# Two-layer cross-attention and expert kernel on eight cores: query and key weights multiplied in layer 0, values folded in the first shift's wait, and layer 0's up products from split halves

## The chip, the cores and the metric

The kernel runs on the 8 cores of one Trainium2 chip. Each core takes 128 of the 1024 tokens and all of the context and weights; the cores exchange nothing. The metric is device time in microseconds of the slowest core, as a median of runs. The engines are named as in the profile: PE (matrix products), ACT, DVE, POOL (GpSimd) and SP, whose queue issues all DMAs.

## The reference

```python
def _L0_xattn_ref(x1, x2, W, b):        # linear in the token and in the context's mean
    part1 = jnp.einsum('bld,ed->ble', x1, W1)
    part2 = jnp.einsum('bld,ed->be', x2, W2) / x2.shape[1]
    return part1 + part2[:, None, :] + b
...
    # _L0_ffn_ref: 8 experts, 512 wide, the token keeps the one with the highest gate
    h = jax.nn.gelu(jnp.einsum('td,edf->etf', x, w1) + b1[:, None, :], approximate=False)
    y = jnp.einsum('etf,efd->etd', h, w2) + b2[:, None, :]
...
    # _L1_xattn_ref: 16 heads of 64 over 6404 keys
    Q = _proj(input_Q, Wq, bq)
    K = _proj(input_K, Wk, bk)
    V = _proj(input_V, Wv, bv)
    scores = jnp.einsum('bhqd,bhkd->bhqk', Q, K) / np.sqrt(DK).astype(np.float32)
    attn = jax.nn.softmax(scores, axis=-1)
    context = jnp.einsum('bhqk,bhkd->bhqd', attn, V)
...
    x = x + _L0_xattn_ref(_layernorm(x, axis=-1), ctx_1024, ...)
    x = x + _L0_ffn_ref(_layernorm(x, axis=-1), ...)
    x = x + _L1_xattn_ref(_layernorm(x, axis=-1), ctx_1024, ctx_1024, ...)
    x = x + _L1_ffn_ref(_layernorm(x, axis=-1), ...)   # 9 gated experts of 512
```

## The kernel before

The program is a row of blocks, and a block ends when every engine has done its part of it: all five then pass a barrier (its branch has the line L306 between layer 0 and the attention).

**Layer 0** (`layer0_block`). SP queues every load in one fixed order: the transposed context `ctxT` in 8 pieces, small biases, the experts' `up` and `down` weights in 4 parts each, `wqT`, `wk` and three head biases, `wo` and `wv`, then the context again by tiles (`ctx_tiles`, 8 pieces). ACT makes the f16 high part of each piece of `ctxT`, DVE sums it, POOL subtracts to get the low part (L343). After the linear layer comes the second layer norm (`ln1`), the router, and 8 experts: PE multiplies f32 `up` weights (L415), ACT takes the gelu (L379), PE multiplies `down` (L426), DVE adds with the gate. POOL ends its part with the spread value bias (L346) and with two casts of context tiles (L351), which wait for `ctx_tiles`. Warming products of a constant (`keep_warm`, L122) fill waits of PE.

**Attention** (`attention_block`). The heads' projections are folded so that context is never projected: for a pair of heads PE makes the query (`query`, L603), ACT adds its bias, PE multiplies it by the key weights (`key_query`, L609, L612), ACT and DVE split the result in `q_h` and `q_l` (L789, L879). `fold_values` (L594) multiplies `wv` by `wo`, and `value_bias_out` (L618) makes the value bias's share of the output, both ahead of the first scores. Then come 8 groups (a group is a pair of heads) of 13 steps. The index t counts steps: step t multiplies 4 key tiles by the queries (`scores`: L634, L635, L638), ACT copies them to a ring slot (L741, L749), DVE keeps the running maximum (L891, L902). When a group's 13 steps are through, `last_maximum` (L913) folds the maximum, PE turns it, DVE makes the shift, PE spreads it (L675). From then on DVE subtracts it from step t-15 (L944), ACT takes the exponential of step t-16 (L759), POOL splits it (L857), and PE weighs the context with it (`weigh`: L659 to L661), for the first time after the scores of t=19. In the first group the queries of pair t are made inside step t, for t of 1 to 7; the stretch from t=13 to t=19 is the first shift's wait, in which there is nothing to weigh yet. A score bank is free again when its maximum is taken, two steps later. Layer 1's experts follow in a last block.

## Time and profile before

| what | value |
|---|---|
| median of 3 runs | 386.3 us (386.22 to 386.5) |
| the profiled execution | 386.57 us |
| its span, slowest core (core 7) | 384.8 us |
| spans of the eight cores | 379.2 to 384.8 us |
| busy on core 7: PE, DVE, ACT, POOL | 350.3, 301.6, 261.5, 240.8 us |

The profile is of one execution; times in it count from the first instruction of the core. The 1.8 us between span and execution lie around the span. Each engine's timeline is a list of merged rows: start, length, engine, line, operation and, in brackets, the idle time ahead and what ended it.

### The profile page before, as it was taken

The numbers are of one execution on the slowest core, as the hardware profiler recorded it, in microseconds if no ns is written. First come the engines' busy times: TensorE is split into PE (matmuls) and PEld (weight loads), VectorE is DVE, ScalarE is ACT, GpSimd is POOL, SyncE is SP. The second block draws the span as 40 slices with busy tenths as digits, with TensorE's granted clock in tenths as the row PEclk, the third lists the DMA queues.
The fourth block names the chain that finished last, engine by engine and source line by source line (L and its number), as shares of the span: only waits on it lengthen the run. The fifth ranks groups of instructions, "written<-read, shape, count | busy, mean of one in ns | idle before, by whom it ended". The sixth has DMA issues, their size and how long they took to land. (4 is left out here: it accounts for less than half of the span.)

```text
span 384.8 us, 10384 instructions; the slowest of 8 cores (379.2 to 384.8 us)
## 1 busy us (share of the span) xinstructions
PE 350.3 (91%) x4439; PEld 325.6 (85%) x4439; DVE 301.6 (78%) x412; ACT 261.5 (68%) x352; POOL 240.8 (63%) x156
## 2 busy tenths in 40 slices
PE   1289499987999999999999999999999999798997
PEld 1279487766999989989999999999999999698987
DVE  3762227889999989898989989898999989981553
ACT  3655267767878878786778778777868785982311
POOL 2650589005766767787788787766757677975500
PEclk9999889999999999999999999999999999989999
DMA  7999800600000000000000000000000006600000
GB/s 172 293 324 294 285 13 2 247 0 2 3 2 2 2 3 2 2 2 2 3 2 2 2 2 3 2 2 3 2 2 2 2 2 226 269 2 2 3 2 9
DMA packets 5727, 21.02 MB, mean 55 GB/s; under 512 B 1305, under 2 KB 1714, under 8 KB 5298
## 3 DMA queue, kind: packets, MB, share of 16 engines
q1 hardware_dynamic: 5682, 20.36, 16.3%
q8 instruction: 35, 0.57, 0.6%
q14 instruction: 10, 0.08, 0.1%
HBM read 20.30 MB, written 0.07 MB: 53 GB/s over the span
## 5 line engine op out<-in xcount | busy, mean ns | idle before, releaser
L857 POOL TENSOR_TENSOR score_ring<-score_ring 128x1024 f16<-128x1024 f32 (+1 forms) x100 | 186.0, 1864 | 86.9 <-ACT score_ring L759 86.6
L659 PE MATMUL pv<-ctx_h,score_ring 128*128 128x129 f16 x816 | 144.1, 221 | 0.4 <-POOL score_ring L857 0.3
L661 PE MATMUL pv<-ctx_h,score_ring 128*128 128x129 f16 x816 | 144.1, 220 | 0.0
L660 PE MATMUL pv<-ctx_l,score_ring 128*128 128x128 f16 x816 | 144.0, 219 | 0.0
L944 DVE TENSOR_TENSOR score_ring<-score_ring,side 128x1024 f32<-128x1024 f32 (+1 forms) x104 | 123.0, 1190 | 0.5 <-PE side L675 0.5
L749 ACT ACTIVATE score_ring<-scores 128x1024 f32<-128x1024 f32 (+1 forms) x91 | 91.7, 1007 | 42.4 <-issue 27.3
L759 ACT ACTIVATE score_ring<-score_ring 128x1024 f32<-128x1024 f32 (+1 forms) x104 | 107.2, 1036 | 15.8 <-DVE score_ring L944 14.8
L634 PE MATMUL scores<-region 128*128 128x256 f16 x408 | 111.3, 273 | 3.7 <-DVE running_max L902 2.5
L638 PE MATMUL scores<-region 128*128 128x256 f16 x408 | 111.2, 273 | 0.0
L635 PE MATMUL scores<-region 128*128 128x256 f16 x408 | 111.2, 273 | 0.0
L902 DVE TENSOR_TENSOR running_max<-scores,running_max 128x1024 f32<-128x1024 f32 x77 | 94.1, 1222 | 19.0 <-ACT score_ring L749 16.8
L660 PEld LDWEIGHTS pv<-ctx_l,score_ring 128*128 128x128 bf16 x816 | 80.4, 99 | 0.9
L659 PEld LDWEIGHTS pv<-ctx_h,score_ring 128*128 128x128 bf16 x816 | 80.0, 98 | 1.5 <-ACT score_ring L759 0.5
L661 PEld LDWEIGHTS pv<-ctx_h,score_ring 128*128 128x128 f16 x816 | 79.8, 98 | 0.0
L634 PEld LDWEIGHTS scores<-region 128*128 128x128 f16 x408 | 40.5, 99 | 9.3 <-DVE running_max L902 4.2
L638 PEld LDWEIGHTS scores<-region 128*128 128x128 f16 x408 | 39.9, 98 | 4.6
L635 PEld LDWEIGHTS scores<-region 128*128 128x128 f16 x408 | 39.9, 98 | 3.6
L343 POOL TENSOR_TENSOR region<-score_ring,region 128x896 f16<-128x896 f32 (+2 forms) x8 | 13.6, 1731 | 13.5 <-DVE region L153 7.7
L891 DVE TENSOR_TENSOR running_max<-scores,running_max 128x512 f32<-128x512 f32 x22 | 15.0, 691 | 4.1 <-ACT score_ring L741 4.1
L741 ACT ACTIVATE score_ring<-scores 128x512 f32<-128x512 f32 (+1 forms) x26 | 15.2, 589 | 3.0 <-PE scores L638 2.3
L1102 ACT ACTIVATE score_ring<-up_ps 128x512 f32<-128x512 f32 x9 | 5.4, 597 | 14.9 <-PE up_ps L1074 14.9
L1012 POOL TENSOR_TENSOR region<-region 128x512 f16<-128x512 f32 x9 | 9.1, 1043 | 8.5 <-DVE xT L153 8.5
(183 smaller groups left out, 366.7 us busy)
## 6 DMA issues: line engine op xcount, KB each, us to landing
ctx_raw<-in_up SPq DMA_DIRECT2D x1, 2304.0 KB, 8.8
region<-in_gate SPq DMA_DIRECT2D x1, 2304.0 KB, 10.9
region<-in_down SPq DMA_DIRECT2D x1, 2304.0 KB, 15.2
score_ring<-in_ctxT SPq DMA_DIRECT2D x5, 448.0 KB, 7.0
score_ring<-in_up SPq DMA_DIRECT2D x4, 512.0 KB, 13.4
score_ring<-in_down SPq DMA_DIRECT2D x4, 512.0 KB, 14.5
ctx_raw<-in_ctx_tiles SPq DMA_DIRECT2D x5, 384.0 KB, 15.0
ctx_raw<-in_ctx_tiles SPq DMA_DIRECT2D x3, 448.0 KB, 15.5
```

The source lines that it names most:

```text
L634: nc.tensor.matmul(out, ops.ctxT_h[:, keys], ops.q_h[:, q], start=True, stop=False)
L635: nc.tensor.matmul(out, ops.ctxT_l[:, keys], ops.q_h[:, q], start=False, stop=False)
L638: last = nc.tensor.matmul(out, ops.ctxT_h[:, keys], ops.q_l[:, q], start=False, stop=True)
L659: nc.tensor.matmul(out, high(t)[:, p], ops.ctx_h[:, tile, 0:AUG], start=begin, stop=False, skip_group_check=True)
L660: nc.tensor.matmul(out[:, 0:D], high(t)[:, p], ops.ctx_l[:, tile, :], start=False, stop=False, skip_group_check=True)
L661: last = nc.tensor.matmul(out, low(t)[:, p], ops.ctx_h[:, tile, 0:AUG], start=False, stop=end, skip_group_check=True)
L741: nc.scalar.activation(slot(t)[:, i * BANK:i * BANK + w], bank(u)[:, 0:w], ACT.Copy).then_inc(evacuated, 1)
L749: nc.scalar.activation(slot(t)[:, 0:w], score_ps[t % 2][:, 0:w], ACT.Copy).then_inc(evacuated, units_of(s))
L759: nc.scalar.activation(slot(t)[:, 0:w], slot(t)[:, 0:w], ACT.Exp, scale=EXP_SCALE).then_inc(exp_done, 1)
L857: nc.gpsimd.tensor_tensor(low(t)[:, 0:w], slot(t)[:, 0:w], high(t)[:, 0:w], ALU.subtract).then_inc(rest_done, 1)
L902: nc.vector.tensor_tensor(running, scores, running, ALU.max).then_inc(max_done, units_of(s))
L944: nc.vector.tensor_tensor(by_tile, by_tile, spread(g).unsqueeze(1).to_broadcast([P, n, ROWS]), ALU.subtract).then_inc(shift_done, 1)
```

## The change

The queries change their algebra. For each head `wq` and `wk` are multiplied once, in layer 0 (`multiply`, 16 products of 64 rows by 129 columns, the 129th column being the key's bias), into `key_query`; ACT copies them out of PSUM (`take_product`). A pair's query is then two products of `key_query` by the normed tokens, and ACT and DVE add the key's bias while they split. The pairs are made at t = 1, 3, 5, 7, 9, 10 and 11. For this `wq`, `wk` and one joint tensor of biases are loaded ahead of the experts' weights, and `wo`, `wv` behind the context tiles.

In layer 0 each `up` product becomes three f16/bf16 products, of the upper halves of the f32 weights (read in place) and of their rests, which POOL subtracts (`up_rest`, 8 of 512 columns). The tokens are split as well. The remaining four low parts of `ctxT` are put between the rests. Value bias and context casts leave layer 0 for the attention. `fold_values` goes to t=14 and t=16, and `value_bias_out` to t=15. The layer norm's epsilon goes from an instruction of DVE into ACT's square root, in all four norms.

```diff
@@ FirstLoads.go_on
-        for dst, s, done in [(self.b1[:], src["b1"], self.b_loaded),
-                             (self.b2[:], src["b2"], self.b_loaded)]:
-            sp.dma_start(dst, s).then_inc(done, 16)
+        self.aw.load_queries(sp)
+        sp.dma_start(self.b2[:], src["b2"]).then_inc(self.b2_loaded, 16)
         for i in range(EXPERT_PARTS):
...
-        self.aw.load_queries(sp)
-        self.aw.load_values(sp)
...
+        self.aw.load_values(sp)
@@ layer0_block, gpsimd
-            for i in range(PIECES):
-                if i == LOW_EARLY:
-                    pool.wait_ge(ln1.ready, 1)
...
-            for i in CTX_HIGH_EARLY:
-                pool.wait_ge(first.ctx_loaded[i], 16)
-                nc.gpsimd.tensor_copy(ops.ctx_h[:, tile_piece(i), 0:D], first.ctx[:, tile_piece(i), :]).then_inc(first.ctx_high, 1)
+            def up_rest(e):
+                w = slice(e * FF, (e + 1) * FF)
+                if e % part == 0:
+                    pool.wait_ge(first.up_loaded[e // part], 16)
+                nc.gpsimd.tensor_tensor(up_low[:, w], first.up[:, w], up_high[:, w], ALU.subtract).then_inc(up_rests, 1)
+
+            for i in range(LOW_EARLY):
+                context_low(i)
+            set_pairs()
+            pool.wait_ge(ln1.normed, 1)
+            for e in range(E):
+                up_rest(e)
+                if e % 2:
+                    context_low(LOW_EARLY + e // 2)
@@ layer0_block, scalar
             ln1.scalar(act)
+            for third in range(2):
+                take_product(third)
             act.wait_ge(shifted, 1)
             nc.scalar.activation(ex[:], ex[:], ACT.Exp).then_inc(exped, 1)
 
             nc.scalar.activation(ops.table_warmer[:], ones[:, 0:1], ACT.Gelu)
-            act.wait_ge(first.b_loaded, 32)
+            take_product(2)
+            act.wait_ge(first.aw.biases_loaded, 16)
@@ layer0_block, tensor
-            keep_warm(nc, b2_ps, ones16, 22)
+            keep_warm(nc, b2_ps, ones16, 10)
+            pe.wait_ge(first.aw.queries_loaded, 32)
+            multiply(0)
+            multiply(1)
             ln1.tensor(pe)
-            keep_warm(nc, b2_ps, ones16, 5)
...
+            multiply(2)
+            pe.wait_ge(high_ready, 1)
...
+                pe.wait_ge(up_rests, e + 1)
                 for f in range(FC):
                     w = slice(e * FF + f * P, e * FF + (f + 1) * P)
-                    last = nc.tensor.matmul(up_ps[e % 2][:, f * TOK:(f + 1) * TOK], first.up[:, w], xT1[:], start=True, stop=True)
+                    out = up_ps[e % 2][:, f * TOK:(f + 1) * TOK]
+                    nc.tensor.matmul(out, up_high[:, w], x_h, start=True, stop=False)
+                    nc.tensor.matmul(out, up_low[:, w], x_h, start=False, stop=False)
+                    if e == 0:
+                        pe.wait_ge(low_ready, 1)
+                    last = nc.tensor.matmul(out, up_high[:, w], x_l, start=False, stop=True)
...
             up(0)
+            pe.wait_ge(router_ready, 1)
+            pe.wait_ge(ln1.ready, 1)
+            nc.tensor.matmul(router_ps[:, 256:256 + E], xT1[:], router[:], start=True, stop=True).then_inc(logits_done, 1)
             up(1)
@@ attention_block, tensor, ahead of the steps
-            pe.wait_ge(aw.values_loaded, 32)
-            for pair in range(4):
-                fold_values(pair)
-            keep_warm(nc, pv_ps, ones16, 16)
+            pe.wait_ge(ops.pairs_set, 2)
+            make_key_bias(0)
+            keep_warm(nc, pv_ps, ones16, 4)
             ln2.tensor(pe)
-            fold_values(4)
             keep_warm(nc, pv_ps, ones16, 6)
...
             query(0)
-            for pair in range(5, PAIRS):
-                fold_values(pair)
-            key_query(0)
-            value_bias_out()
-            pe.wait_ge(fold_taken, 4)
+            make_key_bias(1)
@@ attention_block, the steps and their table
-        QUERY_AT = range(1, PAIRS)
+        QUERY_AT = {1: 1, 3: 2, 5: 3, 7: 4, 9: 5, 10: 6, 11: 7}
+        QUERY_BK_AT = 2
+
+        FOLD_AT, VALUE_BIAS_AT = {STEPS + 1: 0, STEPS + 3: 1}, STEPS + 2
@@ attention_block, vector: the split of a query
-                nc.vector.tensor_tensor(by_head(ops.q_l), heads_of(p), by_head(ops.q_h), ALU.subtract).then_inc(q_low, 1)
+                for i in range(2):
+                    cut = slice((2 * p + i) * TOK, (2 * p + i + 1) * TOK)
+                    last = nc.vector.scalar_tensor_tensor(out=ops.q_l[:, cut], in0=query_ps(p)[:, i * TOK:(i + 1) * TOK],
+                                                          scalar=key_bias[:, 2 * p + i:2 * p + i + 1], in1=ops.q_h[:, cut],
+                                                          op0=ALU.add, op1=ALU.subtract)
```

On POOL, from the low parts of the context in layer 0 over the barrier (the two branches) into the attention, before (`region` holds the parts of `ctxT`, `ctx_raw` the loaded context tiles):

```order
L343 TENSOR_TENSOR region<-score_ring,region 128x896 x5
L343 TENSOR_TENSOR region<-score_ring,region 128x768
L343 TENSOR_TENSOR region<-score_ring,region 128x640 x2
L346 TENSOR_TENSOR score_ring<-ones,bv 128x1024
L351 CAST ctx_h<-ctx_raw 128x6x128 x2
L306 UNCONDITIONAL_BRANCH
L830 UNCONDITIONAL_BRANCH
L832 MEMSET bk_pairs 128x16
```

and now, from the four early parts on (L380 is `up_rest`):

```order
L373 TENSOR_TENSOR region<-score_ring,region 128x896 x4
L366 COPY bq_pairs<-biases 64x8 x2
L368 TENSOR_TENSOR bq_bk<-biases 64x8 x2
L380 TENSOR_TENSOR score_ring<-score_ring 128x512 x2
L373 TENSOR_TENSOR region<-score_ring,region 128x896
L380 TENSOR_TENSOR score_ring<-score_ring 128x512 x2
L373 TENSOR_TENSOR region<-score_ring,region 128x768
L380 TENSOR_TENSOR score_ring<-score_ring 128x512 x2
L373 TENSOR_TENSOR region<-score_ring,region 128x640
L380 TENSOR_TENSOR score_ring<-score_ring 128x512 x2
L373 TENSOR_TENSOR region<-score_ring,region 128x640
L310 UNCONDITIONAL_BRANCH
```

Nothing that reads `ctx_raw` is left ahead of the barrier; eight rests have come in, two ahead of each of the last four low parts.

On PE, from the barrier to the first scores, before (`pv` and `side` are PSUM tiles):

```order
L589 UNCONDITIONAL_BRANCH
L594 MATMUL scores<-score_ring 128x128 x8
L122 MATMUL pv<-ones 128x128 x16
L161 MATMUL side<-ident,scaled 128x128
L594 MATMUL scores<-score_ring 128x128 x2
L122 MATMUL pv<-ones 128x128 x6
L603 MATMUL pv<-xT,wqT 128x128
L594 MATMUL scores<-score_ring 128x128 x6
L609 MATMUL pv<-region,wk 128x128 x2
L612 MATMUL pv<-bk_pairs,region 128x2
L618 MATMUL side<-score_ring 128x128 x8
L634 MATMUL scores<-region 128x256
```

and now (L687 is `make_key_bias`, L695 `query`, L724 the first of `scores`):

```order
L672 UNCONDITIONAL_BRANCH
L687 MATMUL pv<-bq_pairs,score_ring 128x2 x4
L124 MATMUL pv<-ones 128x128 x4
L163 MATMUL side<-ident,scaled 128x128
L124 MATMUL pv<-ones 128x128 x6
L695 MATMUL side<-region,key_query 128x128 x2
L687 MATMUL side<-bq_pairs,score_ring 128x2 x4
L724 MATMUL scores<-region 128x256
```

The sixteen folding products and the eight of the value bias are gone from here.

On PE at t=15 and t=16, now: the last products of the scores of t=15, then the value bias (L708), the spread shift (L766) and the scores of t=16; before, L675 with the spread shift stood directly between the two steps' scores.

```order
L728 MATMUL scores<-region 128x256
L708 MATMUL pv<-score_ring 128x128 x8
L766 MATMUL side<-diagonal,ones 128x256
L724 MATMUL scores<-region 128x256
L725 MATMUL scores<-region 128x256
L728 MATMUL scores<-region 128x256
```

The spread shift, for which DVE waits, is now queued behind eight products.

## Rows read from the trace of the kernel before

**Rows 1.** Spans and mean granted clock of two of the eight cores.

```profile
core 5: 379.2 us, clock 0.995
...
core 7: 384.8 us, clock 0.987
```

**Rows 2.** PE's timeline on core 5: the first product that weighs the context.

```profile
88.11 0.22 PE L659 MATMUL pv<-ctx_h,score_ring 128*128 128x129 f16 x1
```

**Rows 3.** The same on core 7: the first such product and the fourth.

```profile
93.53 0.22 PE L659 MATMUL pv<-ctx_h,score_ring 128*128 128x129 f16 x1
...
93.70 0.22 PE L659 MATMUL pv<-ctx_h,score_ring 128*128 128x129 f16 x1
```

**Rows 4.** POOL's timeline, core 7: low parts, last casts of layer 0, barrier passed.

```profile
23.57 6.20 POOL L343 TENSOR_TENSOR region<-score_ring,region 128x896 f16<-128x896 f32 x4 [7.74 <-DVE region L153]
...
43.85 1.75 POOL L351 CAST ctx_h<-ctx_raw 128x768 f16<-128x768 f32 x2 [3.20 <-DMA ctx_raw<-in_ctx_tiles]
45.91 0.11 POOL L832 MEMSET bk_pairs<- 128x16 f32 x1 [0.31 <-POOLq L306]
```

**Rows 5.** PE's timeline, core 7: up products of two experts, then attention's head.

```profile
33.70 1.06 PE L415 MATMUL up_ps<-region,score_ring 128*128 128x128 f32 x8
...
35.49 1.06 PE L415 MATMUL up_ps<-region,score_ring 128*128 128x128 f32 x8
...
45.94 2.08 PE L594 MATMUL scores<-score_ring 64*128 64x128 f32 x16 [4.88 <-PEq L306]
...
51.65 0.94 PE L594 MATMUL scores<-score_ring 64*128 64x128 f32 x12
...
52.98 2.03 PE L618 MATMUL side<-score_ring 128*128 128x128 f32 x16
54.85 0.27 PE L634 MATMUL scores<-region 128*128 128x256 f16 x1
```

**Rows 6.** ACT's timeline, core 7: first gelus of layer 0, and its last instruction there.

```profile
26.12 2.16 ACT L379 ACTIVATE running_max<-up_ps,b 128x128 f32<-128x128 f32 x8
...
40.88 0.20 ACT L382 ACTIVATE table_warmer<-ones 128x1 f32<-128x1 f32 x1
```

**Rows 7.** Page, costliest groups: the nine subtractions of 512 columns on POOL.

```profile
L1012 POOL TENSOR_TENSOR region<-region 128x512 f16<-128x512 f32 x9 | 9.1, 1043 | 8.5 <-DVE xT L153 8.5
```

**Rows 8.** SP's timeline, core 7: issue of the first part of the down weights.

```profile
9.86 0.56 SPq L284 DMA_DIRECT2D score_ring<-in_down  x1
```

**Rows 9.** DMA issues at 9.8 to 9.9 us: KB, us from issue to landing.

```profile
score_ring<-in_down SPq DMA_DIRECT2D x1, 512.0 KB, 11.6
```

**Rows 10.** The same for the key weights, issued at 15.1 us.

```profile
wk<-in_wk SPq DMA_DIRECT2D x1, 512.0 KB, 18.3
```

**Rows 11.** DVE's timeline, core 7: a query's split, maxima, first subtraction, layer 1's norm.

```profile
59.18 0.42 DVE L879 TENSOR_TENSOR region<-side,region 128x256 f16<-128x256 f32 x1
...
74.63 5.28 DVE L891 TENSOR_TENSOR running_max<-scores,running_max 128x512 f32<-128x512 f32 x8 [0.40 <-ACT score_ring L741]
80.15 0.70 DVE L913 TENSOR_TENSOR side<-scores,running_max 128x512 f32<-128x512 f32 x1 [0.24 <-ACT score_ring L741]
...
87.55 1.21 DVE L944 TENSOR_TENSOR score_ring<-score_ring,side 128x1024 f32<-128x1024 f32 x1
...
357.78 0.29 DVE L138 BATCH_NORM_STATS2 ln_stats<-x 128x6 f32<-128x128 f32 x1 [0.98 <-PEq L523]
...
359.71 0.29 DVE L150 CAST xT_h<-turn_ps 128x128 f16<-128x128 f32 x1 [0.42 <-PE turn_ps L161]
```

**Rows 12.** PE's timeline, core 7: first product of the scores of t=15 and of t=17.

```profile
83.71 0.28 PE L634 MATMUL scores<-region 128*128 128x256 f16 x1 [1.07 <-DVE running_max L899]
...
87.69 0.28 PE L634 MATMUL scores<-region 128*128 128x256 f16 x1 [0.58 <-DVE running_max L902]
```

**Rows 13.** Windows of 1 us, core 7: us, busy of five engines, PEclk, DMA share, GB/s.

```profile
44.00:45.00 1.00, 0.00 (x0) 0.00 (x0) 0.00 (x0) 0.00 (x0) 0.91 (x2) 0.69 0.79 302
```

**Rows 14.** The same on core 3, two us after PE had begun the attention.

```profile
45.00:46.00 1.00, 1.00 (x11) 0.78 (x9) 0.25 (x1) 0.31 (x1) 1.00 (x3) 0.50 0.42 171
```

More of the change, by code:

```diff
@@ L54 @@
 AUG_W = D + 2
+WK_W = D + 1
 PIECES = 8
@@ L156, in scalar @@
         act.wait_ge(self.var_ready, 1)
[L157 removed]
+        self.nc.scalar.activation(self.std[:], self.mv[:, 1:2], ACT.Sqrt, bias=self.eps[:]).then_inc(self.rooted, 1)
     def tensor(self, pe):
@@ L311, in layer0_block @@
         spare = lambda i: ops.query[:, i * TOK:(i + 1) * TOK]
+        x_h, x_l = (spare(3).bitcast(FP16)[:, i * TOK:(i + 1) * TOK] for i in range(2))
+        up_halves = lambda dt, i: first.up.bitcast(dt).rearrange("p (n two) -> p n two", two=2)[:, :, i]
+        up_high, up_low = up_halves(BF16, 1), up_halves(FP16, 0)
         sums, mean, mean_rows = sb("ctx_sums", [P, PIECES]), sb("ctx_mean", [P, 1]), spare(0)
@@ L385, in _, with multiply @@
         def _(pe):
+            def multiply(third):
+                pairs = third_of(third)
+                for pair in pairs:
+                    for i in range(2):
+                        cut = slice((pair - pairs[0]) * WK_W, (pair - pairs[0] + 1) * WK_W)
+                        done = nc.tensor.matmul(product_ps[third][i][:, cut], first.aw.wq[head_rows(i), pair_cols(2 * pair)],
+                                                first.aw.wk[head_rows(i), pair * WK_W:(pair + 1) * WK_W], start=True, stop=True)
+                        if pair == pairs[-1]:
+                            done.then_inc(multiplied[i], 1)
             ln0.tensor(pe)
@@ L472, in _ @@
             link(nc.vector.tensor_tensor(x[:], x[:], linear_ps[:, 0:D], ALU.add))
-            ln1.vector(dve, link)
+            ln1.vector(dve, link, split=(x_h, high_ready, x_l, low_ready))
             dve.wait_ge(logits_done, 1)
@@ L605, in key_query, with fold_values @@
-            def key_query(p):
-                pe.wait_ge(query_ready, p + 1)
-                for i in range(2):
-                    at = (head_rows(i), cols_of(p))
-                    nc.tensor.matmul(query_ps(p)[:, i * BANK:i * BANK + TOK], aw.wk[head_rows(i), pair_cols(2 * p)], ops.query[at], start=True, stop=True)
-                if p == 0:
-                    pe.wait_ge(bk_spread, 2)
-                nc.tensor.matmul(query_ps(p)[:, BANK + TOK:BANK + TOK + 2], ops.query[:, cols_of(p)], bk_pairs[:, 2 * p:2 * p + 2],
-                                 start=True, stop=True).then_inc(keyed, 1)
+            def fold_values(half):
+                if half:
+                    pe.wait_ge(fold_taken, 2)
+                for pair in range(4 * half, 4 * half + 4):
+                    for i in range(2):
+                        at = (head_rows(i), pair_cols(2 * pair))
+                        done = nc.tensor.matmul(fold_ps[i][:, pair % 4 * D:(pair % 4 + 1) * D], aw.wv[at], aw.wo[at], start=True, stop=True)
+                        if pair % 4 == 3:
+                            done.then_inc(folded_values[i], 1)
@@ new lines, in make_key_bias, with query @@
+            def make_key_bias(half):
+                for p in range(half * PAIRS // 2, (half + 1) * PAIRS // 2):
+                    heads = slice(2 * p % (HEADS // 2), 2 * p % (HEADS // 2) + 2)
+                    done = nc.tensor.matmul(key_bias_ps(half)[:, heads], aw.wk[:, p * WK_W:p * WK_W + D], ops.bq_pairs[:, 2 * p:2 * p + 2],
+                                            start=True, stop=True)
+                done.then_inc(key_bias_full, 1)
+            def query(p):
+                if p >= 3:
+                    pe.wait_ge(q_low, p - 1)
+                for i in range(2):
+                    done = nc.tensor.matmul(query_ps(p)[:, i * TOK:(i + 1) * TOK], key_query[:, head_product(2 * p + i)], xT, start=True, stop=True)
+                done.then_inc(query_full, 1)
```

267 lines of the change are left out of this document (155 added, 112 removed).

## The prediction

> **What bounds the kernel now.** I read four views. The spans of the cores first: core 7 is slowest with 384.8 us, core 5 fastest with 379.2 [rows 1]. Then PE's timeline on both for the first product that weighs the context: 88.11 us on core 5, 93.53 on core 7 [rows 2, 3]. From there to the end core 5 takes 291.1 us and core 7 takes 291.3. So all of the 5.6 us between them arose ahead of the first weighing, and what comes behind it takes its time whatever the start was. Nothing in that long part is changed but one small instruction, so the question is only when the first weighing starts.
>
> The timelines up to there show three losses. PE stands still for 4.88 us ahead of the attention [rows 5], though ACT, the last of the others, is done at 41.08 [rows 6]: POOL waits 3.20 us for the context tiles, ends its casts at 45.60 and passes the barrier 0.31 later [rows 4]. From the barrier to the first scores go 8.9 us (45.94 to 54.85), with 2.03 for the value bias alone [rows 5]. The first group's 12 steps to its last maximum take 25.3 us (54.85 to 80.15), while eight half-step maxima without queries take 5.28, so 1.32 a step [rows 5, 11].
>
> **Part by part: the exit from layer 0.** The casts and the value bias leave, so POOL no longer waits there for context tiles. Its new work: 8 rests at 1.04 us [rows 7] and the late low parts, together 6.2 [rows 4], are 14.5 us. It may start when ln1 is normed and the joint biases are set, by my estimate at 23.1 (some half us ahead of the 23.57 of the old late parts), and ends at 37.6.
>
> Before `ln1`, PE now multiplies `wq` by `wk`. `wk` sits in the queue where the first part of `down` was, which landed at 9.86 + 11.6 = 21.5 [rows 8, 9]. That is when PE's shortened warming ends, so it hardly waits. The 12 records at 51.65 are 6 products of 64 rows, so one costs 0.94/6, less its tail, 0.13 us; at the lower clock 0.26, as the eight at 45.94 show [rows 5]. Twelve take 1.6, so the norm's transpose slips by about 0.4. Then the split of the tokens, four more products (0.5), the first rest (24.2) and the first expert's 12 products stand ahead of the router: 12 at (93.70-93.53)/3 = 0.057 are 0.7 us [rows 3]. The router comes 1.4 later, and two copies out of PSUM on ACT, of 0.35 each (a gelu of 128 columns is 0.27 [rows 6]), add 0.7. The first gelu moves from 26.1 [rows 6] to 28.2.
>
> After that an expert cost 35.49-33.70 = 1.79 us, half of it the up products [rows 5]; now it is 0.69 + 0.89 = 1.58. POOL's mean, 14.5/8 = 1.8 with its low parts, is slower than that but starts five us earlier: I find each rest ready about 1 us ahead of its use. Seven periods give back 1.4. ACT so ends near 41.1, as before, and POOL does not matter. Exit at 41.4 in place of 45.9: **-4.5 us**.
>
> Bounds: at best POOL and ACT allow 40.6 (another 0.8 off). At worst each rest comes when POOL's order allows, but a load is late by a us: +1.
>
> One rule speaks against it. DVE's router chain is stretched when POOL works beside it, and POOL now works without a pause. The Trainium skill says so in "SBUF — State Buffer", section "Who interferes with whom": a DVE instruction with two SBUF inputs and a GpSimd instruction that reads SBUF block each other for the whole instruction. By that rule the three such steps of the chain could each wait out a low part, and the gates would come up to 2 us later. By my sum the gates are needed only at 30, when PE turns them, so the price from rows is at most one pair of rests, 2 x 1.04, less 1 us of slack: +1.
>
> **From the exit to the scores.** Layer 1 has the same norm in the clean: 359.71-357.78 = 1.93 from its start to the copy behind the transpose [rows 11], less 0.2 for the epsilon's instruction. Add the copy 0.3, two f32 products at 0.22 (half of 1.79 over four [rows 5]), ACT's two copies with bias 0.65 (two of 0.27 and latency), DVE's two subtractions 0.6. The one of 256 columns took 0.42 [rows 11], so two are between 0.42 and 0.84. That is 3.9 in place of 8.9: **-5.0 us**, between 4.5 and 5.2. The folding products and the value bias are gone from here, and their cover is paid below.
>
> **The first group.** Of the 25.3 us, 12 steps at 1.32 are 15.8 and the lead of the first copy and maximum some 1.4; so each of the seven queries cost 1.15, in PE's chain of two products with ACT between. Now DVE bounds a step with a query: 1.32 + 0.6; PE needs 12 products of 256 columns at twice 0.057, 1.35, and 0.44. Twelve steps are 15.8, seven queries 4.2, the one copy of the keys' bias sums 0.15, the lead 1.4: 21.6 against 25.3. **-3.7 us**. If PE and DVE alternate badly, a step pair has no slack and a query costs 0.2 more each (-2.3); if the queries hide in the pairs (one in two steps), -4.5.
>
> **The first shift's wait.** 16 folding products (2.1 us at 0.13), 8 of the value bias (2.03 [rows 5]), four ACT copies of 0.55 and one addition of 0.29 on DVE come in. At t=14 PE had 1.07 us idle [rows 12]: the first half hides. At t=15 the value bias delays the spread shift from about 85.1 (83.71 + 1.35) to about 87.0; DVE subtracts only at 87.55 [rows 11], so it hides, but the scores of t=16 start 1.4 later. At t=16 the second half covers the 0.58 us idle ahead of t=17 [rows 12] and half a us more. Two ACT copies then push the exponential of t=17 and the maximum of t=18. Following the chain (max frees a bank two steps on, ACT copies it, DVE takes it), the scores of t=20 start 1.4 later, and from the first weighing PE never waits: **+1.4 us**. Nearest bounds: 0.3 (the addition alone) and 2.3 (the whole of the work that isn't in PE's idle time). POOL's casts, subtractions and spread of the bias end near 65, six us ahead of t=15.
>
> **The last norm** saves 0.2. **Sum:** -4.5 -5.0 -3.7 +1.4 -0.2 = -12.0 us on core 7. The profiled execution took 386.6, so 374.6; this is 0.3 over the median, hence 374.3. The slowest of eight takes the worst loads and clock of eight: core 7's excess over the others is mostly the context wait that now falls away, so another core will be last. I keep 0.7 back: **375.0 us**.
>
> **The rivals.**
>
> *The clock drops around the barrier.* On core 7 it went to the lower of the two levels within 4.9 idle us [rows 5, 13]; on core 3 it stood at 0.50 while PE had been busy for two us after a shorter wait [rows 14]. Now the last warming product is near 40.7, and until 45.3 PE works only in scraps. A low stretch like these (3 to 7 us) doubles the 1.35 us of PE a step; DVE's bound of 1.6 hides a fifth: +1.5 to +3.3 us, so 376.5 to 378.3. Likewise if it drops in the 2 us gap before the first gelu. For it: eight cores draw. Against: core 5 waited too and lost nothing visible. 26 in 100.
>
> *The loads come late.* `wk` took 18.3 us from its issue [rows 10]. If that is a latency rather than a place in the queue, it lands at 8.3 + 18.3 = 26.6, PE stands 5 us ahead of `ln1`, and the same delay meets every part: 380. Against it, parts landed in their order. The Trainium skill, "DMA: Bandwidth & Descriptors", section "Queues, rings and completion order", lets a later DMA's data finish ahead of an earlier one's, so order alone promises nothing. 10 in 100.
>
> *The wait at the shift hides all or costs double.* 373.5 or 376; in the forecast's own range.
>
> *Slower than before.* One mechanism: the clock goes low at the barrier and stays there, since PE's products of the first group leave it pauses at DVE's pace. Each us at the low level costs at most half a us; to lose 11.3 us it must last 22.6 us, through the whole first group. The longest low stretch before lasted about seven. It would then be 387 to 390. 2 in 100. A further 2 in 100 for no difference, were loads and clock to come together.
>
> **How the numbers follow.** The forecast has 60 in 100, with its own range 373.0 to 376.5, from the bounds above taken two at a time. Clock 26, loads 10, none or slower 4. To leave out no more than 20, the range runs from 372.5 to 379.5. A measurement of this kernel tells 0.2% (0.8 us) from no change. Faster by over 0.2%: 0.96, within: 0.02, slower: 0.02.
>
> **What would show it.** POOL's first context cast behind the barrier, the barrier at 41 to 42 on every core, first scores less than 4 us later, last maximum of the first group near 67, first weighing near 82, and again 291 us from there to the end. PE's idle time ahead of `multiply` under 1 us, and none ahead of an up product put down to POOL. I am wrong if the clock shows 0.50 inside the first group, if the first gelu comes after 30, or if the stretch behind the first weighing isn't 291 us.

## The result and the profile after

The changed kernel takes **380.3 us** (380.05 to 380.76, four runs) against 386.3 (385.41 to 386.5, four runs) beside it: 0.985 of the time, interval 0.983 to 0.987. A second measurement gives 380.2 and 0.985. The forecast was 375.0, its range ended at 379.5. So the sign was right, and 5.3 of the 11.3 us forecast did not come. The four first experiments below ran while the chip held all cores at a granted clock of 0.81 for long stretches (the kernel before took 410.9 us there), so of them only where the clock fell to 0.50, ahead of 96 us, is read.

The spans and the mean granted clock of the eight cores, to be held against [rows 1]:

```profile
core 0: 377.6 us, clock 0.982
core 1: 374.4 us, clock 0.986
core 2: 375.4 us, clock 0.986
core 3: 377.7 us, clock 0.982
core 4: 371.1 us, clock 1.000
core 5: 373.3 us, clock 0.995
core 6: 377.4 us, clock 0.982
core 7: 378.0 us, clock 0.982
```

The order of the spans is the order of the clocks. Core 4, whose clock never fell, has 371.1 us, less than my sum for core 7 (384.8 - 12.0 = 372.8). Core 7 has 378.0. The first products that weigh the context, core 7 first, then core 4 (they answer to [rows 2, 3]; the line is now L750):

```profile
86.81 0.22 PE L750 MATMUL pv<-ctx_h,score_ring 128*128 128x129 f16 x1
```

```profile
80.99 0.22 PE L750 MATMUL pv<-ctx_h,score_ring 128*128 128x129 f16 x1
```

From there to the end go 291.2 us on core 7 and 290.1 on core 4. The reading that nearly all lies ahead of the first weighing still holds: 5.8 of the 6.9 us between the two cores arose there. The other 1.1 us go with one more stretch at 0.50 on core 7, in the windows from 331 to 333 us, which core 4 does not have; core 7 had the like before the change, in the windows from 338 to 341. PE's timeline shows where the 5.8 us arose. First layer 0, PE's first `down` product (L493) on core 7, then on core 4; the bracket is the idle time ahead:

```profile
29.15 1.27 PE L493 MATMUL down_ps<-score_ring,running_max 128*128 128x128 f32 x7 [2.49 <-ACT running_max L426]
```

```profile
27.73 1.06 PE L493 MATMUL down_ps<-score_ring,running_max 128*128 128x128 f32 x7 [2.35 <-ACT running_max L426]
```

PE stands still for some 2.4 us between the second up product and the first down product on both, since ACT's chain stands in the way: exponential, table load of the gelu, two copies out of PSUM, first gelu. ACT on core 7:

```profile
26.47 0.21 ACT L414 ACTIVATE ex<-ex 128x8 f32<-128x8 f32 x1
26.70 1.28 ACT L416 ACT_TABLE_LOAD   x1
28.00 0.20 ACT L416 ACTIVATE table_warmer<-ones 128x1 f32<-128x1 f32 x1
28.10 0.37 ACT L397 ACTIVATE key_query<-linear_ps 128x258 f32<-128x258 f32 x1
28.37 0.38 ACT L397 ACTIVATE key_query<-b_ps 128x258 f32<-128x258 f32 x1
28.64 2.18 ACT L426 ACTIVATE running_max<-up_ps,biases 128x128 f32<-128x128 f32 x8
```

Behind this wait core 7 loses the clock, and once more in the attention's head. Its busy time by stretches of 1 us; the column behind POOL is the granted clock, 0.50 being 1.2 GHz and 1.00 being 2.4 GHz:

```profile
28.00:29.00 1.00, 0.00 (x0) 0.00 (x0) 0.86 (x3) 1.00 (x5) 1.00 (x2) 1.00 0.85 209
29.00:30.00 1.00, 0.85 (x7) 0.88 (x7) 0.00 (x0) 1.00 (x6) 1.00 (x1) 0.91 0.96 242
30.00:31.00 1.00, 1.00 (x9) 0.94 (x9) 0.26 (x1) 0.82 (x4) 0.51 (x1) 0.50 0.98 336
...
32.00:33.00 1.00, 1.00 (x7) 1.00 (x7) 0.28 (x1) 0.99 (x4) 1.00 (x2) 0.50 1.05 377
...
46.00:47.00 1.00, 0.95 (x10) 0.77 (x11) 0.29 (x1) 0.69 (x2) 1.00 (x2) 0.94 0.57 232
47.00:48.00 1.00, 1.00 (x7) 1.00 (x6) 0.00 (x0) 0.36 (x2) 1.00 (x2) 0.50 0.43 176
...
52.00:53.00 1.00, 1.00 (x7) 0.69 (x6) 0.66 (x1) 0.32 (x2) 1.00 (x2) 0.50 0.00 0
53.00:54.00 1.00, 1.00 (x8) 0.80 (x7) 0.41 (x2) 0.59 (x1) 1.00 (x1) 0.65 0.00 0
```

Six of the eight cores show such a stretch in layer 0, of 3 to 7 us, and six one around the barrier and the first steps, of 3 to 7 us. PE's head of the attention on core 7 answers to [rows 5]; L687 are the key bias sums, products of two columns:

```profile
44.34 1.02 PE L687 MATMUL pv<-bq_pairs,score_ring 128*128 128x2 f32 x8 [0.54 <-PEq L310]
45.23 0.38 PE L124 MATMUL pv<-ones 128*128 128x128 bf16 x4
45.89 0.33 PE L163 MATMUL side<-ident,scaled 128*128 128x128 f32 x1 [0.27 <-DVE scaled L145]
46.05 0.50 PE L124 MATMUL pv<-ones 128*128 128x128 bf16 x6
46.60 1.00 PE L695 MATMUL side<-region,key_query 128*128 128x128 f32 x4
47.39 1.71 PE L687 MATMUL side<-bq_pairs,score_ring 128*128 128x2 f32 x8
48.96 0.37 PE L724 MATMUL scores<-region 128*128 128x256 f16 x1
```

The wait ahead of the attention is 0.54 us now, not 4.88. The row at 47.39 takes 1.71 us where the same row on core 4 takes 0.95. Then the last maxima of the first group, core 7 and core 4:

```profile
72.23 0.70 DVE L1010 TENSOR_TENSOR side<-scores,running_max 128x512 f32<-128x512 f32 x1 [0.17 <-ACT score_ring L833]
```

```profile
66.40 0.70 DVE L1010 TENSOR_TENSOR side<-scores,running_max 128x512 f32<-128x512 f32 x1 [0.17 <-ACT score_ring L833]
```

The table puts these moments together (all in us; "forecast" is the sum's own value for core 7). The barrier is taken at POOL's first row behind it, at 44.30 on core 7 and 41.27 on core 4, which is 0.04 us ahead of PE's first product there.

| stretch | before, core 7 | forecast | core 4 | core 7 |
|---|---|---|---|---|
| first gelu | 26.12 | 28.2 | 27.21 | 28.64 |
| first gelu to barrier | 19.8 | 13.2 | 14.06 | 15.66 |
| barrier to first scores | 8.9 | 3.9 | 3.73 | 4.66 |
| first scores to last maximum | 25.3 | 21.6 | 21.40 | 23.27 |
| last maximum to first weighing | 13.38 | 14.8 | 14.59 | 14.58 |
| first weighing to the end | 291.3 | 291 | 290.1 | 291.2 |

### The profile page after: what moved, and what is told of

Its sections match the earlier page's. It is cut to its first block and busy times, and to the rows that moved or that the text cites. A ratio compares the mean times of both kernels' runs of the same rounds, so it can differ in the third digit from the quotient of the medians.

```text
span 378.0 us, 10464 instructions; the slowest of 8 cores (371.1 to 378.0 us)
## 1 busy us (share of the span) xinstructions
PE 349.7 (93%) x4457; PEld 327.2 (87%) x4457; DVE 299.8 (79%) x414; ACT 262.8 (70%) x358; POOL 249.0 (66%) x167
## 5 line engine op out<-in xcount | busy, mean ns | idle before, releaser
L750 PE MATMUL pv<-ctx_h,score_ring 128*128 128x129 f16 x816 | 144.3, 221 | 0.4 <-POOL score_ring L942 0.3
L841 ACT ACTIVATE score_ring<-scores 128x1024 f32<-128x1024 f32 (+1 forms) x91 | 91.7, 1008 | 43.1 <-issue 27.3
L851 ACT ACTIVATE score_ring<-score_ring 128x1024 f32<-128x1024 f32 (+1 forms) x104 | 107.3, 1037 | 15.1 <-DVE score_ring L1041 14.1
L724 PE MATMUL scores<-region 128*128 128x256 f16 x408 | 112.4, 276 | 1.4 <-DVE running_max L999 1.3
L750 PEld LDWEIGHTS pv<-ctx_h,score_ring 128*128 128x128 bf16 x816 | 80.0, 98 | 1.5 <-ACT score_ring L851 0.5
L724 PEld LDWEIGHTS scores<-region 128*128 128x128 f16 x408 | 40.6, 99 | 7.1 <-DVE running_max L999 2.6
## 6 DMA issues: line engine op xcount, KB each, us to landing
region<-in_gate SPq DMA_DIRECT2D x1, 2304.0 KB, 11.3
```

Source lines behind the costliest of these rows:

```text
L724: nc.tensor.matmul(out, ops.ctxT_h[:, keys], ops.q_h[:, q], start=True, stop=False)
L750: nc.tensor.matmul(out, high(t)[:, p], ops.ctx_h[:, tile, 0:AUG], start=begin, stop=False, skip_group_check=True)
L841: nc.scalar.activation(slot(t)[:, 0:w], score_ps[t % 2][:, 0:w], ACT.Copy).then_inc(evacuated, units_of(s))
L851: nc.scalar.activation(slot(t)[:, 0:w], slot(t)[:, 0:w], ACT.Exp, scale=EXP_SCALE).then_inc(exp_done, 1)
```

## The experiments

The theory: two stretches at the lower clock, each with its own cause, cost core 7 the difference between the last two columns: 1.6 + 0.9 + 1.9 = 4.4 us. (Of the 5.8 us the rest, 1.4, is the later first gelu.) The rivals: the slow cores are late from loads or from PE's queue, and the clock is only seen beside it; or the second stretch follows from the first. In the results, "in layer 0" and "in the head" say on how many of the eight cores the profile shows 0.50 from 26 to 36 us and from 42 to 54 us.

**Filling the waits.** Three kernels keep PE busy with warming products: in layer 0's wait, in the attention's head (where the second sum of the key bias goes to t=5 for it), and in both.

```diff
@@ layer 0, tensor
             up(1)
+            keep_warm(nc, turn_ps, ones16, 40)
             down(0)
@@ attention, tensor
             make_key_bias(0)
-            keep_warm(nc, pv_ps, ones16, 4)
+            keep_warm(nc, pv_ps, ones16, 8)
...
             query(0)
-            make_key_bias(1)
+            keep_warm(nc, pv_ps, ones16, 14)
```

A fourth lets ACT take the last two copies ahead of the exponential, which was meant to shorten PE's wait instead of filling it.

```diff
-            for third in range(2):
+            for third in range(3):
                 take_product(third)
...
-            take_product(2)
             act.wait_ge(first.aw.biases_loaded, 16)
```

> Changed kernel plus 40 warming products (about 2.2 us) in PE's 2.4 us gap of layer 0, between the second up product and the first down product. Theory A (the clock fell in this gap on six cores, at 27 to 30 us, and the low stretch costs core 7 three us of the exit): granted clock 1.00 through layer 0, barrier on core 7 at about 41.3 instead of 44.3, and the time 377.3 or a little under. If the warming is not finished when the gelu comes, up to 0.2 lost. Rival B (the exit is late because of late weight loads and POOL's rests, the clock is only a symptom): barrier stays at 44, time 380.3.

> Changed kernel with the head of the attention kept denser: 8 warming products instead of 4 ahead of the norm's transpose, 14 in place of the second four products of two columns, which go to t=5. Theory A (a second low stretch of 6.8 us, from about 2.6 us behind the barrier into the first group, costs 0.9 us ahead of the scores and 1.9 in the group): no value of 0.50 from 43 to 54 us, first scores 3.7 behind the barrier, last maximum 21.4 behind them, the time 377.5. Rival B (DVE and ACT pace the head and the group, PE's clock hidden): 380.3 or up to 0.5 more for the two-column products inside the group.

> Both fillings together. Theory A: both low stretches away, core 7 like core 4 of the changed kernel's profile (first weighing at 81, span 371 to 372.5), the time 374.3 to 375, so the gains add: 3.0 and 2.8. Rival B: 380.3. Rival C (a budget: with one stretch away the other only moves): 377 to 378, and a low stretch somewhere ahead of 60 us on most cores.

> Changed kernel with ACT's last two copies of the multiplied weights ahead of the exponential instead of ahead of the first gelu; nothing else. ACT has 0.65 us idle ahead of the exponential on core 4, none on core 7. First gelu 0.6 earlier, PE's gap 1.8 instead of 2.4 us. Theory A (the gap's length decides on the clock): the low stretch in layer 0 becomes rarer, time 377 to 379.5. Without an effect on the clock: 379.7, by the 0.6 alone. Rival B (loads bound layer 0): 380.3.

They took 406.4, 406.2, 405.8 and 405.5 us beside 410.9. The theory is read from their traces. With the first wait filled no core shows 0.50 in layer 0, and six still do in the head; with the head filled one does in the head and five in layer 0; with both filled none shows it anywhere ahead of 96 us. The early copies leave it on seven of eight in layer 0, but they did not do what was expected of them: PE's wait was still 2.13 to 2.47 us, not 1.8, since the exponential now came later on ACT. So this kernel does not tell whether a shorter wait would have kept the clock. Then the first three once more on another chip, with the changed kernel itself:

> The changed kernel once more, beside the three edits below on the same chip. All theories: 380.3 us as in its first measurement (ratio 0.985), with the granted clock at 0.50 for 2 to 3 us around 29 to 32 and for 4 to 7 us around 46 to 53 on most cores.

> Only the wait of PE between the second up product and the first down product is filled with 40 warming products. Theory (two stretches at the lower clock, each priced apart): the 0.50 in layer 0 goes, the barrier comes at 41.5 to 42.5 on every core in place of 43.5 to 44.3, and the time falls by the 2 to 3 us that core 7's layer 0 lost against core 4's: 377.3 to 378.3. The stretch behind the barrier stays. Rival (layer 0 of core 7 is late from its loads and copies, and the clock is only seen beside it): the barrier stays near 44 and the time near 380. Rival (the second stretch is a consequence of the first): both go, 375.

> Only the attention's head is changed: 8 warming products in place of 4 ahead of the norm's transpose, and 14 behind query 0 where the second key bias stood, which goes to t=5. Theory: the 0.50 behind the barrier goes on nearly all cores, barrier to first scores is 3.8 where core 7 took 4.66, first scores to last maximum 21.5 where it took 23.3; the stretch in layer 0 stays, and the time is about 380.3 - 2.8 = 377.5. Rival (DVE bounds the group and the clock there costs nothing): group stays at 23, time 380.

> Both of these edits together. Theory: the two losses add, no 0.50 before 96 us, all eight cores start weighing at 81 to 82.5, and the time is 380.3 - 5.6 = 374.7, from 374 to 375.5. Rival (one loss contains the other, or the slowest core is late from something else): 377 to 378, no better than the better of the two alone.

| kernel | us (lowest to highest) | ratio to before | in layer 0 | in the head |
|---|---|---|---|---|
| changed | 380.2 (378.9 to 380.2) | 0.985 (0.980 to 0.990) | 4 | 5 |
| first wait filled | 378.2 (377.4 to 378.7) | 0.980 (0.976 to 0.983) | 0 | 7 |
| head filled | 379.5 (378.7 to 380.2) | 0.982 (0.978 to 0.987) | 6 | 3 |
| both | 376.9 (376.7 to 377.1) | 0.976 (0.973 to 0.980) | 0 | 2 |

The first edit takes away its own stretch on all cores and leaves the other, so the second does not follow from the first. The second edit thins out its own, from six and five cores of eight to one and three, and leaves the one in layer 0. In layer 0 the stretch from first gelu to barrier is 14.1 us on all but two of the cores at the full clock (14.4 on these), and 15.4 to 15.7 on those with a low stretch (17.0 on core 2 of the changed kernel, whose stretch was the longest): the 1.6 us as expected, and the rival that only loads are late is refuted.

The price in the head and the group rests on the cores compared in the traces: the head's edit alone came to 379.5 us where 377.5 was expected, not told apart from the changed kernel. And both edits together give 3.3 us, not 5.6. One reason is the edit itself: with the second key bias at t=5 the first group takes 22.2 us where it took 21.4 on cores at the full clock. PE on core 6 of this kernel, the slowest, in layer 0's wait:

```profile
26.89 2.40 PE L124 MATMUL turn_ps<-ones 128*128 128x128 bf16 x40
29.54 0.68 PE L493 MATMUL down_ps<-score_ring,running_max 128*128 128x128 f32 x4 [0.26 <-ACT running_max L426]
```

The other reason stands in the first of these rows. This core reaches its wait late: its first gelu is at 29.0 where the fastest core has it at 27.3.

**The thin products.** Two kernels take all of the key bias sums out of the head and make them in layer 0's wait, behind 10 warming products; the head then has 24 and 14 warming products. The second of them also drops the 10 warming products ahead of the first `multiply`.

```diff
             up(1)
+            keep_warm(nc, turn_ps, ones16, 10)
+            pe.wait_ge(ops.pairs_set, 2)
+            for p in range(PAIRS):
+                done = nc.tensor.matmul(turn_ps[:, 384 + 2 * p:386 + 2 * p], first.aw.wk[:, p * WK_W:p * WK_W + D], ...)
+            done.then_inc(bias_sums, 1)
             down(0)
@@ the second kernel
-            keep_warm(nc, b2_ps, ones16, 10)
             pe.wait_ge(first.aw.queries_loaded, 32)
             multiply(0)
```

> From the changed kernel: the key bias sums (8 products of two columns, f32, some 1.8 us of PE) are made in layer 0, in the wait between the second up product and the first down product behind 10 warming products, and copied by DVE in layer 0; in the attention's head warming products (24 and 14) stand in their place. Theory: the group is back at 21.4 (it is 22.2 with the second sum at t=5), barrier to scores 3.7, the head keeps the clock on all cores, and if two-column products keep the clock up in layer 0 as well, all weigh by 80.5 to 82.8: 376.0. Rival (PE busy with two-column products counts for little for the clock, as in the head of the changed kernel): 0.50 in layer 0 on most cores, +1.6 us there: 377 to 378.

> The same, and the 10 warming products ahead of the first multiply are gone. They and the multiply run at half rate on most cores (10 in 1.27 us). Theory (the late first gelu, 27.7 on the mean of cores and 29 on the slowest, comes from PE's queue ahead of the norm's transpose): multiply and first gelu come 0.6 to 1.2 us earlier, time 375. Rival (wq and wk have not landed by then, or the clock stays low longer without the warming): first gelu unchanged or later, time equal or worse.

They take 376.8 us (376.2 to 377.2; ratio 0.976, 0.973 to 0.978) and 377.6 (376.9 to 378.3; 0.978, 0.974 to 0.981), not told apart. In both no core falls to 0.50 in the head, and barrier to scores (3.7) and first group (21.4) are as on core 4 on all sixteen. In layer 0 three and one of eight cores fall, though PE was hardly idle there. (Core 6 of each takes 15.1 us from first gelu to barrier at the full clock: its PE waited 0.46 and 0.63 us for a rest from POOL, which no core of the changed kernel did.) Core 3 of the first, PE's rows and then its stretches:

```profile
26.64 0.72 PE L124 MATMUL turn_ps<-ones 128*128 128x128 bf16 x10
27.20 1.90 PE L505 MATMUL turn_ps<-bq_pairs,score_ring 128*128 128x2 f32 x16
29.30 0.57 PE L493 MATMUL down_ps<-score_ring,running_max 128*128 128x128 f32 x3 [0.20 <-ACT running_max L426]
```

```profile
28.00:29.00 1.00, 1.00 (x10) 1.00 (x10) 0.90 (x4) 0.99 (x5) 1.00 (x2) 1.00 0.99 332
29.00:30.00 1.00, 0.80 (x7) 0.74 (x8) 0.08 (x1) 1.00 (x5) 1.00 (x2) 0.99 1.07 315
30.00:31.00 1.00, 1.00 (x8) 0.94 (x8) 0.11 (x1) 0.97 (x4) 1.00 (x2) 0.50 1.00 278
```

PE's record is full from 26.64 to 29.1, and the clock still falls at 30. The same wait filled with 40 products of 128 columns never let it fall, on any core of the seven kernels that had it. The Trainium skill, "TensorE: Matmul & The Clock Gate", section "What's actually happening", has a monitor of how busy PE has been set the clock. The traces agree that what PE did shortly before decides, but add that the profile's busy share does not tell it: products of two columns hold the clock less well than those of 128.

As to the late first gelu: without the warming products PE starts the first `multiply` 3.9 to 4.2 us behind the product for the router near 16 instead of 4.6 to 5.2, but the first gelu comes only some 0.3 us earlier against that product (11.0 on the mean of cores, not 11.3). So for most of it PE's queue is not what makes it late.

**What the miss is made of.** One kernel computes everything but splits the sums: half in layer 0's wait behind 20 warming products, half behind the last down product. The other leaves the key bias sums out (a constant stands for them) and has 40 warming products in the wait.

> From the changed kernel: 20 warming products and then half of the key bias sums (4 products of two columns) in the wait ahead of the first down product; the other half behind the last down product ahead of 4 warming products in place of 12; the attention's head has only warming products (24 and 14) beside the norm and the query. Theory: with half of the thin products and twice the warming the clock holds in layer 0 on most cores, nothing is added to the group (21.4) or the barrier (first gelu + 14.1): 375.8 to 376.3, faster than both kernels. Rival: the thin products still let the clock fall, in layer 0 or behind the barrier, on some cores: 376.8 and more.

> The same with the key bias sums left out (a constant set by POOL stands in their place, so this part of the computation is left out) and 40 warming products in layer 0's wait. It shows the change with the clock up and without any cost of the edit. Theory (the clock is nearly all of the miss): no 0.50 before 96 us, barrier at first gelu + 14.1, to first scores 3.7, group 21.3, all as forecast; what is left is that the slowest of eight begins its first gelu near 28.8, not 28.2: first weighing at 82.5, time 375.5. Rival (something else costs too): 376.5 or more.

They take 376.8 (376.1 to 378.1; ratio 0.979, 0.976 to 0.982) and 376.2 (375.7 to 376.7; 0.977, 0.975 to 0.979). In neither does any core show 0.50 ahead of 96 us. The first reached the time that its rival gave, but not by the rival's cause: its slowest core had its first gelu at 29.7. With the clock up and no cost of the edit 4.1 of the 5.3 us missed come back by the times, close to the 4.4 read on core 7. These times are from different chips, and the kernel before was itself 1.1 us faster beside this one; by the ratios, 0.977 against 0.985, it is 3.1 us. So the clock is 3 to 4 us of the miss. What is left is on the slowest core of that kernel: the first gelu at 29.3, then barrier 14.05 later, scores 3.73, last maximum 21.40, first weighing 14.58, each as on core 4. The spans of its fastest and its slowest core:

```profile
core 1: 371.7 us, clock 1.000
...
core 4: 374.4 us, clock 0.995
```

No full version is told apart from the others: with both waits filled or the sums moved they take 376.8 to 377.6 us, at ratios of 0.976 to 0.979 where the changed kernel has 0.985.

**The shift's wait.** In the kernel with both waits filled folding and value bias are left out, their result replaced by a constant.

```diff
-                    if t in FOLD_AT:
-                        pe.wait_ge(aw.values_loaded, 32)
-                        fold_values(FOLD_AT[t])
-                    if t == VALUE_BIAS_AT:
-                        value_bias_out()
```

> The kernel of both warming edits with the value folding and the value bias left out entirely (t=14 to t=16 on PE, two times two copies on ACT, one addition on DVE); the output weights are a constant set by POOL, so this part of the computation is left out. It measures the term +1.4 of the first shift's wait by taking its whole cause away. Theory: last maximum to first weighing goes from 14.59 back to 13.2 to 13.4, time 376.9 - 1.2 = 375.7. Rival (it all hides in PE's idle time, and the 14.59 comes from something else, as DVE or POOL's casts): 14.4 to 14.6 stays, 376.9.

It takes 375.9 us (375.1 to 376.4; ratio 0.973, 0.970 to 0.976), and from last maximum to first weighing go 13.68 us in place of 14.59. Last maximum and first weighing on its core 7:

```profile
68.55 0.70 DVE L1009 TENSOR_TENSOR side<-scores,running_max 128x512 f32<-128x512 f32 x1 [0.17 <-ACT score_ring L833]
```

```profile
82.23 0.22 PE L750 MATMUL pv<-ctx_h,score_ring 128*128 128x129 f16 x1
```

So 0.9 of the 1.2 us is the folding and the value bias. The other 0.3 (13.68 against 13.38 before) is something else that I did not trace.

**Who freed the barrier.** The forecast gave it to the casts that leave layer 0. The change also puts the loads of `wo` and `wv` behind those of the context tiles. In the kernel with both waits filled either or both are put back.

```diff
@@ casts back: layer 0, gpsimd, behind the rests
+            for i in range(2):
+                pool.wait_ge(first.ctx_loaded[i], 16)
+                nc.gpsimd.tensor_copy(ops.ctx_h[:, tile_piece(i), 0:D], first.ctx[:, tile_piece(i), :])
@@ casts back: attention, gpsimd
-            for i in range(PIECES):
+            for i in range(2, PIECES):
...
@@ values ahead: FirstLoads.go_on
+        self.aw.load_values(sp)
         for i in range(PIECES):
             sp.dma_start(self.ctx[:, tile_piece(i), :], ...)
-        self.aw.load_values(sp)
```

> The kernel of both warming edits (376.9 us, barrier 41.4 to 43.1, POOL done with layer 0 at 36.8 to 37.8), and POOL's first two casts of context tiles stand ahead of the barrier again, as they did before the change. My prediction put the whole 4.5 us at the barrier down to these casts leaving. Theory A (the casts leaving is what frees the barrier): the two pieces land near 40 and later, POOL ends its casts 1 to 3 us behind the others, barrier at 43 to 45 and time 378 to 380. Rival B (the order of the loads did it: the two value weights, 1 MB or some 3 us of the queue, now stand behind the context tiles): the pieces land by 38, both casts (1.75 us) fit into the 4.7 to 5.4 us that POOL waits at the barrier, barrier and time unchanged, 376.5 to 377.3.

> The kernel of both warming edits (376.9 us) with one more edit: the two value weights load ahead of the context tiles again, as before the change; the casts stay behind the barrier. Theory (either of the two, the casts leaving or the loads' order, is enough to free the barrier): barrier at first gelu + 14.1 and time 376.9, unchanged, since POOL's casts behind the barrier end well ahead of the first weighing. Rival: the casts behind the barrier now wait for tiles and the spread of the value bias comes too late for t=15, so last maximum to first weighing grows beyond 14.6: 377.5 to 379.

> The value weights ahead of the context tiles and the two casts ahead of the barrier, both as before the change, in the kernel of both warming edits. Theory: the tiles land some 3 us later (40 to 43), the casts end at 42 to 45.5, the barrier comes at 42.5 to 45.5 on the slower cores and first weighing follows: 378.5 to 380.5. Rival (the tiles come early anyway since wq and wk left the place ahead of them): barrier unchanged, 377.

| | casts behind the barrier | casts ahead of it |
|---|---|---|
| values load behind the tiles | 376.9 us, 0.976 | 377.2 us, 0.977 (0.974 to 0.980) |
| values load ahead of them | 377.1 us, 0.979 (0.977 to 0.981) | 379.7 us, 0.987 (0.984 to 0.989) |

Only both together cost, 2.6 us against the values alone in the same comparison. POOL's casts ahead of the barrier on core 5, first with the values behind, then with both as before (to be held against [rows 4]):

```profile
37.63 0.82 POOL L392 CAST ctx_h<-ctx_raw 128x768 f16<-128x768 f32 x1
38.61 0.83 POOL L392 CAST ctx_h<-ctx_raw 128x768 f16<-128x768 f32 x1 [0.16 <-DMA ctx_raw<-in_ctx_tiles]
42.83 0.32 POOL L929 MEMSET ctx_h<- 128x50 f16 x1 [3.39 <-POOLq L310]
```

```profile
42.14 0.82 POOL L392 CAST ctx_h<-ctx_raw 128x768 f16<-128x768 f32 x1 [4.22 <-DMA ctx_raw<-in_ctx_tiles]
43.16 0.83 POOL L392 CAST ctx_h<-ctx_raw 128x768 f16<-128x768 f32 x1 [0.20 <-DMA ctx_raw<-in_ctx_tiles]
44.28 0.32 POOL L929 MEMSET ctx_h<- 128x50 f16 x1 [0.29 <-POOLq L310]
```

In the first POOL is done 3.4 us ahead of the barrier, in the second the barrier waits for it. In the second six of eight cores also fall to 0.50 in the head, though it is filled; on core 5 PE had stood 2.36 us at the barrier, on core 4 only the usual 0.5, so the wait is not the whole reason. These falls are part of the 2.6 us: barrier to first scores is 4.3 to 4.8 us on the six, not 3.7.

The two together do not bring the old barrier back. With both back PE's wait at it is 0.5 to 2.4 us over the eight cores, where it was 1.9 to 4.9 before the change, and the barrier comes at 42.6 on the mean of the cores (44.3 at the latest), against 44.0 (45.9) before and 42.2 (43.1) with both waits filled. So on the mean the pair accounts for some 0.5 us of the 1.9 gained. POOL's first cast, which waits for its load on all cores in both traces, starts at 40.0 on the mean and not at 41.7: the context tiles land earlier for another reason, which no run here isolates, and the chips may differ as well.

## Why the prediction was wrong, point by point

**The step that failed** is the rival of the clock: "The clock drops around the barrier", with 26 in 100, "likewise if it drops in the 2 us gap before the first gelu". I had both places, and took them as two names for one loss of 1.5 to 3.3 us. They are two losses. Core 7 has both: 1.6 us in layer 0, 0.9 in the head and 1.9 in the group, 4.4 in all. And I held that the clock would stay up, 60 in 100; the low stretch showed on 6 and 6, and again on 4 and 5, of eight cores. The first of my signs of being wrong, 0.50 inside the first group, came true. What I named against the rival, that core 5 had waited as well and lost nothing, is a draw of one core; the time is that of the slowest of eight. The trace before had the others: in the head the clock is at 0.50 on cores 0, 2, 3, 4 and 7, after waits of 2.1 to 4.9 us, and stays up only on cores 1, 5 and 6, after 1.9 to 2.8.

**The clock stood in the sum as well.** The 8.9 us from barrier to scores before are those of core 7 with its clock down. On core 5, where it stayed up, PE's first row behind the barrier and the first scores were

```profile
42.58 1.16 PE L594 MATMUL scores<-score_ring 64*128 64x128 f32 x16 [1.92 <-PEq L306]
...
49.44 0.27 PE L634 MATMUL scores<-region 128*128 128x256 f16 x1
```

so 6.9 us. Of the term of -5.0 the edit is worth some 3, and 2 were the clock coming back, which I counted as certain and then gave 26 in 100 against.

**A slip in the exit's sum.** The first gelu was to come 2.1 us later and the periods to give back 1.4, yet I wrote that ACT ends as before. By those terms it ends 0.7 later. A period came out at 1.6 us (1.58 forecast), and first gelu to barrier at 14.06 us, not the 13.2 that my sum held. On core 4 the two errors cancel: first gelu 1.0 earlier than forecast, barrier 41.27 for 41.4. The term was then -3.8, not -4.5.

**The cause of that term.** The barrier did come free, and POOL's first cast stood behind it. But the casts' leaving was only one of two edits of which either is enough; the loads' order, which I had counted as part of no term, does the same alone. And the two together explain only part of the term, as the barrier with both put back shows; the rest stays open.

**What held.** Barrier to scores 3.73 for 3.9 (the terms that I wrote down for it add up to 3.7), the first group 21.4 for 21.6, the shift's wait 1.2 for 1.4 (0.9 of it the named work), and 291 us behind the first weighing, all where the clock stayed up. The loads came in time: `wk` landed 11.5 us after its issue on core 7, by the page's list of DMA issues, against a bound of 18.3 [rows 10], and no wait stood ahead of `multiply`. No up product of core 7 or 4 waited for POOL's rests, though one core in each of two later kernels did. The rule on POOL and DVE sharing SBUF cost nothing either: a step of eight columns of the router's chain took up to 0.77 us beside POOL, but the gates were done at 28.9 on core 7 and first used at 31.7.

**The slowest of eight.** I had kept 0.7 us for it. With the clock up the slowest core's first gelu was at 28.6 to 29.9 in the runs above, where the sum had 28.2, and the profiled executions took 2.1 to 2.9 us more than their slowest span (1.8 before). These make up the 1.2 us between 376.2 and 375.0, or more than that by the ratios. Why the cores spread over 2 us up to there was not settled: within one run they already differ by 0.9 to 2.7 us when PE makes the product for the router near 16.

## What to carry to other kernels

Count every place where the clock can fall, give each its own price, add them, and ask for the chance that the slowest of all cores has them all, not one core. Read the price of a stage on a core whose clock stayed up; on one whose clock was down, part of the gain is only the clock coming back. A change that takes out a long wait leaves short ones next to thin work, and there the clock goes too. Where a change does two things that free the same wait, either may be enough, and a term belongs to the pair until one has been put back alone.

## What the runs showed of the hardware

On core 7 the clock fell to 0.50 about 0.7 us after a wait of 2.49 us had ended. Over the four profiles in which this wait was left open (the changed kernel twice, the head filled twice) it fell on all 16 cores with a wait of 2.41 to 2.49 us and on 5 of the 16 with 2.35 or 2.36; what makes the two lengths was not traced. Filled with two-column products instead of idle time the same place fell on three of eight, with half of these and 20 products of 128 columns on none. A low stretch lasts 3 to 7 us once begun, however busy PE then is, and cost 1.6 us in layer 0 and 1.9 in the first group, where DVE is the bound at the full clock.
